# Opening stage 2's sums with a residual during stage 1, the last context tile in halves, and statistics read from the banks

## What was changed

- TensorE opens the four sums of batch 0 in stage 2 with the residual (X times the identity, start=True): banks 0 and 1 after context tiles 27 and 28 (k = 11 and 12 of batch 1), banks 2 and 3 after stage 1. Before, tile 0's products opened them and the residual came behind these.
- The last context tile is quantised and centred in two halves of 1024 columns, and TensorE takes two banks of it after each half.
- Batch 1's statistics read the PSUM banks when their sums are done, and ScalarE's copies of these banks wait for the statistics. Before, the copies waited for the sums and the statistics for the copies.
- VectorE masks two banks of weight tile 0 ahead of these statistics and two behind the variance. Before, all four came ahead of them.

```diff
--- before.py
+++ after.py
@@ -172,6 +172,8 @@
         lo_ready = sem("lo_ready")
         fp32_ready = sem("fp32_ready")
         ctx_quantised = sem("ctx_quantised")
+        ctx_half = sem("ctx_half")
+        conv_half = sem("conv_half")
         conv_ready = sem("conv_ready")
         conv_used = sem("conv_used")
         sum_done = sem("sum_done")
@@ -479,9 +481,13 @@
                 for k in range(1 + 2 * CONV, KT - LATE):
                     pe.wait_ge(conv_ready, c + k + 1)
                     stage1_tile(b, k, (c + k) % CONV, False)
+                    if b == 1 and k in (11, 12):
+                        residual_first(k - 11)
                 for j in range(NB):
                     for k in range(KT - LATE, KT):
-                        if j == 0:
+                        if b == 1 and j == 0:
+                            pe.wait_ge(conv_half, 1)
+                        elif j == (NB // 2 if b == 1 else 0):
                             pe.wait_ge(conv_ready, c + k + 1)
                         last = stage1_bank(b, k, (c + k) % CONV, j, False, k == KT - 1)
                         if j == NB - 1:
@@ -495,6 +501,13 @@
                 for j in range(NB):
                     nc.tensor.matmul(bank[4 * b + j][:, :], ident[:, :], X[:, b, j * BANK:(j + 1) * BANK],
                                      start=False, stop=False)
+
+            def residual_first(j):
+
+                pe.wait_ge(x1_copied[0], NB)
+                pe.wait_ge(fp32_ready, j + 1)
+                nc.tensor.matmul(bank[j][:, :], ident[:, :], X[:, 0, j * BANK:(j + 1) * BANK],
+                                 start=True, stop=False)
 
             def between0():
                 pe.wait_ge(q_ready, 2)
@@ -522,7 +535,7 @@
                                                 start=False, stop=False)
                     return last
                 return nc.tensor.matmul(out, xt32[:, k, rows], raw[:, (2 * k + 1) % RAW, cols],
-                                        start=k == 0, stop=k == KT - 1)
+                                        start=k == 0 and b == 1, stop=k == KT - 1)
 
             def weights_are_there(k, h):
 
@@ -541,14 +554,11 @@
                 return last
 
 
-            pe.wait_ge(fp32_ready, 4)
+            residual_first(2)
+            residual_first(3)
             for j in range(NB):
                 pe.wait_ge(weight_ready, j + 1)
                 stage2_bank(0, 0, j)
-            pe.wait_ge(x1_copied[0], NB)
-            for j in range(NB):
-                nc.tensor.matmul(bank[j][:, :], ident[:, :], X[:, 0, j * BANK:(j + 1) * BANK],
-                                 start=False, stop=False)
             transposes(1, 4, 1)
             stage2_row_tile(1, 0)
             pe.wait_ge(fp32_ready, 8)
@@ -763,6 +773,15 @@
                     nc.scalar.activation(ctx8[c % CONV], raw[:, c % RAW, :], ACT.Identity, bias=z2,
                                          scale=r2).then_inc(ctx_quantised, 1)
 
+            def last_context():
+
+                act.wait_ge(raw_in[RAW - 1], CTX_TILES // RAW * 16)
+                act.wait_ge(conv_ready, CTX_TILES - CONV)
+                for h in range(2):
+                    half = slice(h * D // 2, (h + 1) * D // 2)
+                    nc.scalar.activation(ctx8[CONV - 1][:, half], raw[:, RAW - 1, half], ACT.Identity, bias=z2,
+                                         scale=r2).then_inc(ctx_half if h == 0 else ctx_quantised, 1)
+
             act.wait_ge(spread_ready, 1)
             for n, src in enumerate((x1_scale, x1_zp, x2_scale, x2_zp)):
                 act.dma_start(spread[n:n + 1, P + n:P + n + 1], src.unsqueeze(0)).then_inc(scalars_in, 16)
@@ -780,10 +799,7 @@
             high_halves(4, q1t_at, 1)
             def x1_copies(b, banks=range(NB)):
                 for j in banks:
-                    if b == 0:
-                        act.wait_ge(x1_read, j + 1)
-                    else:
-                        act.wait_ge(*((sum_done, 4 + j) if j < NB - 1 else (conv_used, 2 * KT)))
+                    act.wait_ge(x1_read, NB * b + j + 1)
                     nc.scalar.activation(X[:, b, j * BANK:(j + 1) * BANK], bank[4 * b + j][:, :], ACT.Identity,
                                          bias=0.0, scale=s12).then_inc(x1_copied[b], 1)
 
@@ -812,7 +828,8 @@
                 last.then_inc(mask_read, 1)
 
             fp32_copies(8, 0)
-            context(*range(28, CTX_TILES))
+            context(*range(28, CTX_TILES - 1))
+            last_context()
             mask_sum(0, 0, 0)
             x1_copies(1)
             mask_sum(1, 0, 1)
@@ -1180,7 +1197,13 @@
             then(vec.reciprocal(fscale, finv))
             then(vec.tensor_scalar(gs[:, :], gs[:, :], 1.0 / XSCALE, None, ALU.mult))
             vec.tensor_scalar(us[:, :], us[:, :], fscale, 1.0 / XSCALE, ALU.mult, ALU.mult).then_inc(scale_ready, 1)
-            context(*range(27, CTX_TILES))
+            context(*range(27, CTX_TILES - 1))
+            dve.wait_ge(conv_used, CTX_TILES - CONV)
+            for h in range(2):
+                half = slice(h * D // 2, (h + 1) * D // 2)
+                dve.wait_ge(*((ctx_half, 1) if h == 0 else (ctx_quantised, CTX_TILES)))
+                vec.tensor_scalar(conv[:, CONV - 1, half], ctx8[CONV - 1][:, half], zc2, None,
+                                  ALU.subtract).then_inc(conv_half if h == 0 else conv_ready, 1)
 
             def blocks_on(k):
 
@@ -1232,12 +1255,13 @@
 
 
             blocks_on(0)
-            mask_weights_0(0, 1, 2, 3)
+            mask_weights_0(0, 1)
             for j in range(NB):
-                dve.wait_ge(x1_copied[1], j + 1)
-                last = vec.bn_stats(stats[:, 1, 6 * j:6 * j + 6], bank[4 + j][:, :])
-            then(last)
+                dve.wait_ge(*((sum_done, 4 + j) if j < NB - 1 else (conv_used, 2 * KT)))
+                vec.bn_stats(stats[:, 1, 6 * j:6 * j + 6], bank[4 + j][:, :]).then_inc(x1_read, 1)
+            dve.wait_ge(x1_read, 2 * NB)
             scaled_variance(1)
+            mask_weights_0(2, 3)
             normalise_half(3, 1, s12, copied=x1_copied[1])
             masked_tile(1, 0, 1)
             masked_tile(2, 0, 2)
```

## The program it belongs to

```python
x = x + matmul(fake_quant(layernorm(x)), fake_quant(ctx))         # ctx: 2 x 2048 x 2048
x = x + einsum('bsk,nk->bsn', layernorm(x), weight * elem_mask)   # 2048 x 2048, mask by blocks of 32 x 32
x = x + (silu(n @ gate_w.T) * (n @ up_w.T)) @ down_w.T            # n = layernorm(x); 7168 hidden features
```

## Baseline

| | before |
|---|---|
| Median of 3 runs | 715.5 us (715.49 to 716.18) |
| Profiled execution, its own time | 716.84 us |
| Its span in the profile | 715.0 us |
| TensorE (PE) busy | 685.7 us, 96% |
| VectorE (DVE) busy | 554.2 us, 78% |
| ScalarE (ACT) busy | 297.1 us, 42% |
| TensorE's waits between 60 and 190 us for VectorE's context tiles / masked weights / low parts | 3.7 / 0.7 / 0.3 us |

### Its profile

One profiled execution on the slowest core, in us unless ns is written; L12 is line 12 of the kernel. 1 busy time (PEld: TensorE's weight loads), 2 busy tenths in 40 slices (PEclk: granted clock), 3 DMA queues, 4 the chain that ended last, 5 costly groups with the idle time before them and its releaser, 6 DMA issues.

```text
span 715.0 us, 11583 instructions
## 1 busy us (share of the span) xinstructions
PE 685.7 (96%) x4714; PEld 497.7 (70%) x4714; DVE 554.2 (78%) x644; ACT 297.1 (42%) x409; POOL 114.2 (16%) x177
## 2 busy tenths in 40 slices
PE   1799899999999999999999999999999999999998
PEld 1344446788698888888888888888885444445544
DVE  5997788999899977677767767776789898594337
ACT  4999987878435323333232323232355132100000
POOL 0000000004004212311231132122101111211100
PEclk9999999999999999999999999999999999999999
DMA  8999999999919999999999999998873989999971
GB/s 366 413 420 422 421 424 385 422 420 302 211 32 193 211 211 211 179 166 186 172 165 171 196 162 160 172 195 147 147 146 57 183 163 185 210 184 229 175 145 60
DMA packets 49963, 161.23 MB, mean 225 GB/s; under 512 B 4216, under 2 KB 4472, under 8 KB 41464
## 3 DMA queue, kind: packets, MB, share of 16 engines
q0 software_dynamic: 38528, 88.09, 67.9%
q1 hardware_dynamic: 11376, 72.41, 24.7%
q10 hardware_dynamic: 8, 0.00, 0.0%
HBM read 246.47 MB, written 2.10 MB: 348 GB/s over the span
## 4 chain that ended last, share of the span: by engine, by line
PE 74%; DVE 9%; DMA 8%; ACT 6%; issue 3%; POOL 0%; DVEq 0%; ACTq 0%; SPq 0%; POOLq 0%
PE bank L578 44%; PE bank L659 20%; PE bank L521 8%; ACT q L763 3%; DMA raw<-in_mask_t 2%; DMA raw<-in_ctx 2%; DMA ring<-in_down 1%; PE bank L675 1%; ACT raw L810 1%; DVE conv L1096 1%; DVE raw L1198 1%; DMA ring_odd<-in_up 1%; PE bank L450 1%; PE bank L524 1%; DVE stats L1008 1%
## 5 line engine op out<-in xcount | busy, mean ns | idle before, releaser
L578 PE MATMUL bank<-xc,ring 128*128 128x256 f16 x2016 | 222.4, 273 | 0.0
L578 PEld LDWEIGHTS bank<-xc,ring 128*128 128x128 f16 x2016 | 197.3, 98 | 23.3 <-issue 0.6
L578 PE MATMUL bank<-xc,ring_odd 128*128 128x256 f16 x1024 | 113.9, 273 | 0.3 <-ACT quad L938 0.3
L578 PEld LDWEIGHTS bank<-xc,ring_odd 128*128 128x128 f16 x1024 | 100.1, 98 | 12.1 <-issue 0.5
L763 ACT ACTIVATE q<-raw,small 128x2048 uint8<-128x2048 f32 x32 | 65.7, 2090 | 3.0 <-DMA raw<-in_ctx 2.8
L457 PE MATMUL bank<-conv,xt 128*128 128x512 f16 x256 | 58.0, 379 | 9.1 <-DVE conv L1096 7.3
L414 POOL DMA_DIRECT2D ring<-in_down x56 | 30.8, 552 | 162.5 <-PE bank L659 134.9
L375 POOL DMA_DIRECT2D ring<-in_gate x28 | 20.4, 727 | 219.1 <-ACT raw L810 109.0
L457 PEld LDWEIGHTS bank<-conv,xt 128*128 128x128 f16 (+1 forms) x256 | 24.6, 98 | 42.4 <-issue 11.3
L1096 DVE TENSOR_SCALAR conv<-q,small 128x2048 f16<-128x2048 uint8 x32 | 40.5, 1284 | 11.4 <-ACT q L763 10.9
L659 PE MATMUL bank<-ring,hid_c 128*128 128x512 f16 x208 | 46.2, 379 | 0.0
(11 more groups left out here) (160 smaller groups left out, 959.1 us busy)
## 6 DMA issues: line engine op xcount, KB each, us to landing
raw<-in_ctx SPq DMA_DIRECT2D x32, 1024.0 KB, 17.4
ring<-in_down POOLq DMA_DIRECT2D x56, 512.0 KB, 7.9
raw<-in_mask_t SPq DMA_DIRECT2D x16, 1024.0 KB, 11.9
raw<-in_w_t SPq DMA_DIRECT2D x15, 1024.0 KB, 10.2
ring<-in_gate POOLq DMA_DIRECT2D x28, 512.0 KB, 11.1
ring<-in_up POOLq DMA_DIRECT2D x28, 512.0 KB, 13.8
ring_odd<-in_gate POOLq DMA_DIRECT2D x26, 512.0 KB, 10.9
ring_odd<-in_up POOLq DMA_DIRECT2D x26, 512.0 KB, 12.9
```

Source lines behind the costliest of these rows:

```text
L578: last = nc.tensor.matmul(to[:, g * 2 * P:(g + 1) * 2 * P], w_block(n, x, p)[:, g, k, :], xc[:, c, k, :, :].rearrange("p h r -> p (h r)"), ...
```

## On the chip

The edit hardly moved the run time (+0.21%).

The changed kernel took 717.17 us, the median of 16 runs (716.55 to 718.61), beside 715.74 us for the kernel before (16 runs, 714.83 to 717.04): ratio 1.0021, 95% interval 1.0013 to 1.0028. It is 1.4 us slower, between 0.9 and 2.0. The prediction was 716.5 us, range 715.4 to 717.6; the time lies in the range, in its upper part.

A forecast was written before the change was run, and what follows sets the result against it. The prediction took the VectorE and ScalarE chain of waits, not TensorE, to bound the seam between stages 1 and 2; batch 1's later square root adds 1.0 us: 715.5 + 1.0 = 716.5 us, range 715.4 to 717.6.

The forecast's parts named there:

- TensorE doesn't bound the seam between stages 1 and 2: Between stages 1 and 2: waits run through VectorE and ScalarE, on matmuls only from 127.12 us; moving the residual shortens nothing.
- The root comes 1.0 us later, at about 101.9: ScalarE, batch 1: copies run 97.3 to 99.8, the second mask sum until about 101.9, then the square root, 1.0 us later.
- The last two masks of weight tile 0 fill VectorE's wait: VectorE, behind batch 1's variance: the other two masks, 1.25 us, fill its wait for the square root.
- The delay passes on without slack to the matmuls that set the end: Normalisation, high halves of x and split weights follow without slack to 127.12 us; nearly all of 1.0 us reaches the end.
- The total, 1.0 us: Whole kernel: 715.5 us before plus 1.0 us from the later square root gives 716.5 us.
- The way to 717.5 us: Second mask sum ends 2 us later, holds its buffer's reload, and the whole 2 us reach the split weights; no own chance.
- Were the root not held, about 0.2 us would be gained: With the square root not held, masks three and four still occupy VectorE until 101; gain about 0.2 us; no own chance.
- The chances: Whole kernel's time: faster by over 0.2% 6%, within 0.2% 67%, slower by over 0.2% 27%.

## Looking back

### Why the prediction was right, and what it missed

**The main cause of the loss is that the square root for batch 1 runs 0.93 us later, held on ScalarE by a mask sum that stands ahead of it.** In the changed kernel ScalarE's copies of batch 1's banks wait for VectorE's statistics, so they begin at 97.42 us instead of 94.82. ScalarE takes its instructions in order: copies, second mask sum, root. The second mask sum, which has nothing to do with the statistics, therefore ends at 101.97 instead of 99.89, and the root, which overlaps only its last 0.10 us, starts at 101.87 instead of 100.94, although its variance is ready 1.2 us earlier than before (99.72 instead of 100.90). Putting the root ahead of that mask sum, and changing nothing else, brought the kernel from 717.17 to 715.95 us (ratio to the kernel before 1.0001, interval 0.9992 to 1.0010, where the changed kernel has 1.0021); letting the copies go first again brought 715.96.

Point by point:

- *TensorE doesn't bound the seam between stages 1 and 2, so taking the residual from it gains nothing.* Right. The residual's 3.60 us no longer stand between the first weight tile's products and the transposes, and TensorE's waits there grew from 0.69 us to 1.37 and 1.37. With the residual's move and the halved tile alone the kernel took 716.24 us, ratio 1.0004 (0.9995 to 1.0013). The move does spare something once the masks are late: with the statistics' new order alone, the residual left where it was, the kernel took 717.93 us, and the chain of waits ran from the late masks through TensorE.
- *The root comes 1.0 us later, at about 101.9.* Right: 101.87, 0.93 us later. The forecast took the copies to end at 99.8 and the mask sum to last 2.1 us; they ended at 99.90, and it lasted 2.07.
- *The last two masks of weight tile 0 fill VectorE's wait.* Right: they ran from 99.76 to 101.04, and VectorE then idled 1.05 us until the root.
- *The delay passes on without slack to the matmuls that set the end.* Right for the 0.93 us: the rows on the chain up to weight tile 4, whose matmuls are the first of these, stand 0.92 or 0.93 us later, one after another.
- *The total, 1.0 us.* Too small by the trace; a term was left out. The sum took the rest of the chain as unchanged. One piece grew: from the block mask's transpose to the mask of weight tile 4, the first in VectorE's loop, it took 0.50 us instead of 0.14. 0.93 + 0.36 = 1.29, and tile 4's matmuls were 1.28 us late; the times say 1.4 us, and their interval, 0.9 to 2.0, holds 1.0 as well. One more small instruction and one more wait, added to the old kernel's VectorE list far ahead of that loop, brought the same 0.50 us and put the matmuls 0.35 us later against the first mask sum. In the change it is the halved last tile that lengthens the list so: alone, it brought the gap too. Of the 0.67 us between 716.5 and 717.17, a further 0.24 are the start of the sum: the kernel before has a median of 715.74 us over 16 runs, 715.5 over the three that were known.
- *The way to 717.5 us: the mask sum that ends 2 us later holds its buffer's reload, and all of it reaches the end.* It didn't happen. The reload was issued at 101.99 instead of 99.92 us and landed 13.0 us later, at 115.0, and its mask was summed only from 121.64 on. The range's upper end, 717.6 us, lies just above this way's figure; that it held a time which came about otherwise is in part luck.
- *Were the root not held, about 0.2 us would be gained.* Right for the normalisation: with the root ahead of the mask sum it began 8.21 us after the first mask sum's start instead of 8.45 before. But the 0.36 us gap takes that back, and the end of the first batch's products with the last weight tile, counted alike, is 0.12 us later than before: no gain in the time.
- *The chances: 67% for within 0.2%, 27% for slower by more.* The ratio of 1.0021 lies at this line and its interval, 1.0013 to 1.0028, on both sides of it, so the runs don't say which of the two came.

Why the copies must wait for the statistics, or the statistics for the copies, the Trainium skill tells in "PSUM — Partial Sum Buffer" (PSUM bank collisions raise a hardware error): two engines may not access the same bank in the same partitions at once, reads included. No run here shows this; both orders were run, and each kept the two apart.

### What to carry to other kernels

A step that is moved ahead on one engine is worth nothing if the engine that takes it up next runs its instructions in order and has other work ahead of it: write down the next engine's whole list up to the instruction that matters, with what each entry now waits for. Where a wait is turned around (copies behind statistics), everything behind the waiting instruction moves with it; put the short instruction that others wait for ahead of the long one that nobody awaits. And work taken off an engine that waits in that stretch becomes a longer wait.

### What was unexpected of the hardware

- A place in a list of instructions can have a price. One VectorE instruction and one wait more, executed 40 us earlier in idle time, made the first mask in a loop start 0.50 us instead of 0.14 after the instruction before it. All six kernels whose list ahead of the loop is longer by one instruction and one or two waits show 0.50; the kernel before shows 0.14, and the one whose list is longer by one wait alone shows 0.15. No other lengths were tried, so a longer list isn't shown to be worse in general. The loop's next round shows 0.04, before and after the change. The Trainium skill, "Runtime: NRT & Kernel Launch" (Instruction fetch mechanics), says that instructions are fetched by DMA in blocks and that a jump out of the fetched part stalls; but no packet of the instruction queues falls between 119 and 125 us in the changed kernel, so this trace doesn't show such a fetch, and the mechanism stays open.
- A wait of TensorE can cost its clock, and the wait's length alone doesn't decide whether it does. With the residual's move and the halved tile alone TensorE waited 2.13 us in one piece, and the granted clock then fell to 0.50 until about 107 us: 16 transposes took 3.05 us instead of 1.94, 24 f32 matmuls 11.38 instead of 10.57. But with the statistics' new order alone it waited 2.23 us in one piece and the granted clock stayed 1.00, as it did in the changed kernel, where TensorE waited 1.37 us and, after 1.98 us of matmuls, again 1.37 us. Nor does one kernel always behave alike: of eleven executions of the kernel whose clock fell here, six had a mean granted clock of 0.999 or 1.000. What decides stays open. The Trainium skill, "TensorE: Matmul & The Clock Gate" (Part 1), gives the clock gate two states, 1.2 and 2.4 GHz; the trace agrees with 0.50 and 1.00 (0.80 is a mean over a stretch that holds both: 1.00 up to 103.4 us, 0.50 from 103.6 us on).
